# A six-layer decoder in one kernel: softplus order in the Mamba stage, fewer matmuls in cross attention, and the exponent ahead of the last tile's sums in the product-key experts

## The edit

Mamba: ScalarE's softplus steps for the next chunk move one or two scan steps earlier, TensorE's four `softsum` parts stand together behind step 6, and centring, squares, inverse root and gating move by one step. Cross attention: the input of the stage is no longer centred by a matmul (it comes out of a layer norm); normalised context and input are interleaved in `cn` so that one matmul makes a sequence's values where there were two; the residual is added by VectorE (`add_input`) and no more by a matmul. Experts: `exponent` stands ahead of the last `totals`, and ScalarE waits for that tile's sums (`d3`) before its last exponentials.

```diff
                         if s == 2 and not last:
                             xdbl(i + 1, 1 - q)
-                        if s == 4 and not last:
+                        if s == 3 and not last:
                             dtp(i + 1)
...
-                        if s == 7 and not last:
-                            softsum(i + 1, 1 - q, 0)
-                            softsum(i + 1, 1 - q, 1)
-                        if s == 8 and not last:
-                            softsum(i + 1, 1 - q, 2)
-                        if s == 9 and not last:
-                            softsum(i + 1, 1 - q, 3)
-                        if s == 11 and not first:
+                        if s == 6 and not last:
+                            for part in range(4):
+                                softsum(i + 1, 1 - q, part)
+                        if s == 10 and not first:
                             centre(i - 1, i + 1 if last else i + 2)
...
                         decays(i, s)
-                        if s == 0 and not (isinstance(i, int) and i < 2):
-                            rsqrt(i - 2)
                         if s == 3 and not last:
                             silus(i + 1, 1 - q)
-                        if s == 5 and not last:
+                        if s == 4 and not last:
                             rows(i + 1)
+                        if s == 6 and not last:
+                            absolutes(i + 1)
                         if s == 7 and not last:
-                            absolutes(i + 1)
+                            exponential(i + 1)
+                            for h in range(HALF):
+                                relu(i + 1, h)
                         if s == 8 and not last:
-                            exponential(i + 1)
-                            relu(i + 1, 0)
+                            lost_part(i + 1)
                         if s == 9 and not last:
-                            relu(i + 1, 1)
-                        if s == 10 and not last:
-                            lost_part(i + 1)
-                        if s == 11 and not last:
                             logarithm(i + 1, 1 - q)
                         if s == 12 and not last:
                             step_copy(i + 1, 1 - q)
+                        if s == 14 and not first:
+                            squares(i - 1)
                         if s == 15 and not first:
-                            squares(i - 1)
+                            rsqrt(i - 1)
...
-                        if s == 14:
+                        if s == 13:
                             gated(i, q, 0)
...
-        cn = st.two("cn", [128, 2, CH])
+        cn = st.two("cn", [128, SEQ, 2, S])
...
                     PE.done(pe.matmul(pX[u][:, 0, :], g["cen"][:], cin[u][:], start=True, stop=True), u, "cenC")
-                    PE.done(pe.matmul(pX[u][:, 1, :], g["cen"][:], xs[u][:], start=True, stop=True), u, "cenL")
...
-                    for k in range(2):
-                        mm = pe.matmul(pX[u][k * S:(k + 1) * S, 2 + b // 4, (b % 4) * 128:(b % 4 + 1) * 128],
-                                       cn[u][:, k, b * S:(b + 1) * S], W["xwkv"][:, 128:256], start=True, stop=True)
-                    return mm
+                    return pe.matmul(pX[u][:, 2 + b // 4, (b % 4) * 128:(b % 4 + 1) * 128],
+                                     cn[u][:, b, :, :].rearrange("p k t -> p (k t)"), W["xwkv"][:, 128:256], start=True, stop=True)
...
-                    pe.matmul(pX[u][:, 3, :], g["cen"][:], xs[u][:], start=True, stop=False)
-                    PE.done(pe.matmul(pX[u][:, 3, :], wo[:], ao[u][:], start=False, stop=True), u, "out")
+                    PE.done(pe.matmul(pX[u][:, 3, :], wo[:], ao[u][:], start=True, stop=True), u, "out")
...
-                    for k, n in enumerate("CL"):
-                        await_(act, PE, u, it, "cen" + n)
-                        A_.done(act.activation(sq[u][:, k, :], pX[u][:, k, :], ACT.Square), u, "sq" + n)
+                    await_(act, PE, u, it, "cenC")
+                    A_.done(act.activation(sq[u][:, 0, :], pX[u][:, 0, :], ACT.Square), u, "sqC")
+                    await_(act, V_, u, it, "xs")
+                    A_.done(act.activation(sq[u][:, 1, :], xs[u][:], ACT.Square), u, "sqL")
...
-                    await_(act, PE, u, it, "out")
-                    A_.done(act.activation(sq[u][:, 0, :], pX[u][:, 3, :], ACT.Square, bias=cb[:]), u, "sqo")
+                    await_(act, V_, u, it, "xo")
+                    A_.done(act.activation(sq[u][:, 0, :], xo[u][:], ACT.Square), u, "sqo")
...
+                def add_input(it, u):
+                    await_(dve, PE, u, it, "out")
+                    V_.done(dve.scalar_tensor_tensor(xo[u][:], pX[u][:, 3, :], cb[:], xs[u][:], ALU.add, ALU.add), u, "xo")
+
                 def norm(it, u):
                     await_(dve, A_, u, it, "rs")
-                    V_.done(dve.scalar_tensor_tensor(g["resid"][:, cols(it * 2 + u)], pX[u][:, 3, :], cb[:],
-                                                     rs[u][:, 0, :], ALU.add, ALU.mult), u, "norm")
+                    V_.done(dve.tensor_tensor(g["resid"][:, cols(it * 2 + u)], xo[u][:], rs[u][:, 0, :], ALU.mult), u, "norm")
...
                     if A:
                         guard(it, u)
                         normalise(it, u, "C")
+                    if Bm:
+                        add_input(jt, v)
+                    if A:
                         normalise(it, u, "")
...
                         totals(it, u, 2)
+                        exponent(it, u)
                         totals(it, u, 3)
-                        exponent(it, u)
...
+                    if c == TILES - 1:
+                        await_(act, P_, u, it, "d3")
                     await_(act, PE, v, jt, f"g{c}")
```

More of the change, by code:

```diff
@@ L522, in _ @@
                 over_chunks(act, body)
-                rsqrt(NCH - 2)
                 squares(NCH - 1)
@@ L770, in cross @@
         st = Stage(nc, ctx, "x",
-                   pe="cenC cenL varC varL kC qk msC ms v sim pT av out vout",
+                   pe="cenC varC varL kC qk msC ms v sim pT av out vout",
                    act="sqC sqL lnC rsC lnL rsL sqkC gkC sqk gq gk lnkC rskC lnk rsk vs exp pT av sqo ln rs",
-                   dve="xs hatC affC hatL affL gdC gd knC qn mb mask max sub sum rec pn norm",
+                   dve="xs hatC affC hatL affL gdC gd knC qn mb mask max sub sum rec pn xo norm",
                    pool="")
@@ L787, in cross @@
         pr, pT = st.two("pr", [128, SEQ, 128]), st.two("pT", [128, 2, CH])
-        ao = st.two("ao", [128, CH])
+        ao, xo = st.two("ao", [128, CH]), st.two("xo", [128, CH])
         s_cin = [st.sem(f"cin{u}") for u in range(2)]
@@ L822, in context_keys @@
                     await_(pe, V_, u, it, "affC")
-                    PE.done(pe.matmul(pX[u][:, 0, :], W["xwkv"][:, 0:128], cn[u][:, 0, :], start=True, stop=True), u, "kC")
+                    PE.done(pe.matmul(pX[u][:, 0, :], W["xwkv"][:, 0:128], cn[u][:, :, 0, :], start=True, stop=True), u, "kC")
                 def queries_keys(it, u):
                     await_(pe, V_, u, it, "affL")
-                    pe.matmul(pX[u][:, 2, :], W["xwq"][:], cn[u][:, 1, :], start=True, stop=True)
-                    PE.done(pe.matmul(pX[u][:, 3, :], W["xwkv"][:, 0:128], cn[u][:, 1, :], start=True, stop=True), u, "qk")
+                    pe.matmul(pX[u][:, 2, :], W["xwq"][:], cn[u][:, :, 1, :], start=True, stop=True)
+                    PE.done(pe.matmul(pX[u][:, 3, :], W["xwkv"][:, 0:128], cn[u][:, :, 1, :], start=True, stop=True), u, "qk")
                 def context_norms(it, u):
@@ L1013, in hat @@
                     await_(dve, A_, u, it, "rs" + n)
-                    V_.done(dve.tensor_tensor(cn[u][:, k, :], pX[u][:, k, :], rs[u][:, k, :], ALU.mult), u, "hat" + n)
+                    x = xs[u][:] if k else pX[u][:, k, :]
+                    seq = lambda t: t.rearrange("p (b t) -> p b t", t=S)
+                    V_.done(dve.tensor_tensor(cn[u][:, :, k, :], seq(x), seq(rs[u][:, k, :]), ALU.mult), u, "hat" + n)
                     await_(dve, V_, u, it, "hat" + n)
-                    V_.done(dve.tensor_scalar(cn[u][:, k, :], cn[u][:, k, :], (W["gx"], W["gl"])[k][:], (W["bx"], W["bl"])[k][:],
+                    V_.done(dve.tensor_scalar(cn[u][:, :, k, :], cn[u][:, :, k, :], (W["gx"], W["gl"])[k][:], (W["bx"], W["bl"])[k][:],
                                               ALU.mult, ALU.add), u, "aff" + n)
@@ L1104, in experts @@
                    dve="xs top best hm0 z rz f0 l0 hm1 f1 l1 f2 l2 f3 l3 w0 w xo norm",
-                   pool="d0 pairs d1 bx d2 d3 nb")
+                   pool="d0 pairs d1 bx d2 nb d3")
         PE, A_, V_, P_, pX = st.PE, st.ACT, st.DVE, st.POOL, st.pX
```

## The computation

```python
x = layernorm(x + mamba(x))            # block 1
x = layernorm(x + cross(ctx, x, mask)) # block 2
x = layernorm(x + experts(x))          # block 3
# mamba: u = silu(conv(x W_in)); dt, B, C = u W_x;  dt = softplus(dt W_dt + b)
#        h_t = exp(dt_t A) h_(t-1) + dt_t u_t B_t;  y = h C + u D;  out = (y silu(z)) W_o
# cross: xn = layernorm(ctx); ln = layernorm(x); q = ln W_q
#        k, v = split(concat([xn W_kv, ln W_kv]))
#        out = softmax(mask(rms(q) rms(k)^T)) v W_out + b_out     # 2 heads of 64
# experts: the 8 best keys of 64 on each of two halves, their 64 pair sums, the 8 best of those;
#        w = silu(x . down[idx]) * softmax(scores); sum of w * up[idx], plus a gated MLP
```

## Baseline

| | us | PE busy | DVE busy | ACT busy | POOL busy | PE clock |
|---|---|---|---|---|---|---|
| median of three runs | 2826.13 | | | | | |
| profiled execution, its own time | 2827.05 | | | | | |
| its span | 2825.0 | 2328.8 | 1892.1 | 1688.8 | 1092.6 | 0.916 |
| 0 to 1040 (Mamba) | 1040 | 818.87 | 839.34 | 628.33 | 823.12 | 0.88 |
| 1040 to 1400 (cross attention) | 360 | 291.44 | 190.27 | 224.18 | 0.00 | 0.91 |
| 1470 to 2140 (experts) | 670 | 549.05 | 420.92 | 425.72 | 235.81 | 0.93 |

### Profiler output for the unedited kernel

The page is one execution under the profiler, slowest core; times in us unless marked ns, Lnnn a source line. Parts: engine busy times, 40 slices in busy tenths (PEclk is TensorE's granted clock), DMA queues, the critical chain, the costliest instruction groups (busy, mean ns, idle before and its releaser), DMA issues. The chain is left out here.

```text
span 2825.0 us, 28084 instructions
## 1 busy us (share of the span) xinstructions
PE 2328.8 (82%) x8116; PEld 994.1 (35%) x8116; DVE 1892.1 (67%) x3399; ACT 1688.8 (60%) x2443; POOL 1092.6 (39%) x468
## 2 busy tenths in 40 slices
PE   5787888888788588888678888888788877999998
PEld 2222222222222134444344444444333344444443
DVE  2888888888888845555366666766455535666665
ACT  3665666666666466666466655666488765444444
POOL 2888989889898800000144444434200000000000
PEclk9788998989888889999799999999899989999999
DMA  4565556555564210000000000000100030000000
GB/s 113 115 131 113 116 113 132 112 120 115 118 134 108 61 36 12 11 11 7 0 1 1 0 0 0 0 0 0 35 0 0 0 120 1 12 8 11 7 11 11
DMA packets 65527, 133.97 MB, mean 47 GB/s; under 512 B 16896, under 2 KB 18240, under 8 KB 65344
## 3 DMA queue, kind: packets, MB, share of 16 engines
q1 hardware_dynamic: 65472, 133.30, 20.3%
HBM read 60.90 MB, written 5.24 MB: 23 GB/s over the span
## 5 line engine op out<-in xcount | busy, mean ns | idle before, releaser
L537 POOL TENSOR_TENSOR dbu<-rep,bcs 128x1024 f32<-128x1024 f32 x256 | 603.3, 2387 | 58.7 <-DMA rep<-dtd 58.6
L1154 POOL TENSOR_TENSOR f_total<-f_S 128x2048 f32<-128x2048 f32 x64 | 230.9, 3618 | 741.3 <-ACT f_S L1294 488.2
L338 PE MATMUL pY<-hc,add 128*32 128x512 f32 x1024 | 305.8, 692 | 156.4 <-POOL hc L546 88.4
L610 DVE TENSOR_TENSOR_SCAN dA<-dA,dbu 128x1024 f32<-128x1024 f32 x160 | 365.1, 2282 | 26.2 <-ACT dA L408 15.3
L408 ACT ACTIVATE dA<-rep,nega 128x504 f32<-128x504 f32 x512 | 326.5, 669 | 51.2 <-DVE hs L610 44.2
L1761 PE MATMUL g_ps<-g_xs,gw_w 128*128 128x512 f32 x576 | 271.6, 594 | 0.5 <-ACT g_rs L1835 0.5
L1343 DVE SCALAR_TENSOR_TENSOR f_val<-f_total,f_best,f_val 128x512 f32<-128x512 f32 (+1 forms) x256 | 177.2, 748 | 138.7 <-ACT f_val L1273 138.7
L546 POOL TENSOR_TENSOR hc<-hs,bcs 128x1024 f32<-128x1024 f32 x96 | 226.4, 2358 | 93.2 <-DVE hs L610 93.0
L610 DVE TENSOR_TENSOR_SCAN hs<-dA,dbu 128x1024 f32<-128x1024 f32 x96 | 218.9, 2281 | 19.0 <-ACT dA L408 19.0
L1206 PE MATMUL f_ps<-eye,f_val 128*128 128x128 f32 x1024 | 150.9, 311 | 89.9 <-DVE f_hm L1314 78.9
L1822 ACT ACTIVATE g_sa<-g_ps,gw_b 128x512 f32<-128x512 f32 x144 | 98.7, 685 | 204.5 <-PE g_ps L1761 203.7
(11 more groups left out here) (304 smaller groups left out, 4135.6 us busy)
## 6 DMA issues: line engine op xcount, KB each, us to landing
rep<-dtd SPq DMA_DIRECT2D x512, 128.0 KB, 2.4
bcs<-rows_out SPq DMA_DIRECT2D x128, 256.0 KB, 6.2
xin<-in_xT SPq DMA_DIRECT2D x16, 256.0 KB, 8.0
xre<-in_xT SPq DMA_DIRECT2D x16, 256.0 KB, 2.6
x_cin<-in_ctxT SPq DMA_DIRECT2D x16, 256.0 KB, 2.5
e_cT<-in_ctxT SPq DMA_DIRECT2D x16, 256.0 KB, 3.2
e_cr<-in_ctxrow SPq DMA_DIRECT2D x16, 256.0 KB, 3.6
out<-g_res SPq DMA_DIRECT2D x16, 256.0 KB, 2.0
```

The costliest lines, as they stand in the source:

```text
L338: mm = pe.matmul(pY[c4 * BLKD:(c4 + 1) * BLKD, h, :], add4[:], hc[s % 4][:, j, :], start=False, stop=(qd == QUADS - 1), skip_group_check=True)
L537: pool.tensor_tensor(dbu[s % 4][:], rep[cp % 2][:, :, 1, :], bcs[q][:, qd, None, 0, :].to_broadcast([128, 2, CH]), ALU.mult).then_inc(s_db ...
L610: dve.tensor_tensor_scan(flat(dA[k] if here else hs[pool_before(s) % 2]), flat(dA[k]), flat(dbu[s % 4]), 0.0, ALU.mult, ALU.add).then_inc( ...
L1154: P_.done(pool.tensor_tensor(grid(total[c][:]), S_[u][:, 0, t, 0:ROWS].unsqueeze(3).to_broadcast([128, PKH, ROWS, NK]), S_[u][:, 1, t, :]. ...
```

## Forecast, written ahead of the run

No engine is saturated where the change acts; a chain of waits paces each of three stages. Gains of 57 (Mamba), 57 (experts) and 14 (cross attention) make 128 us from 2826, so 2698 us, range 2655 to 2740.

## Timing with the edit

The kernel now needs 4.6% less time.

The changed kernel takes 2698.82 us (median of four runs, 2695.83 to 2699.54) against 2827.32 us for the kernel before (four runs, 2824.11 to 2829.41): a ratio of 0.9544, 95% interval 0.9528 to 0.9561. The forecast was 2698 us.

A forecast was written before the change was run, and what follows sets the result against it.

The forecast's parts named there:

- the step product's wait: Mamba: VectorE's step product waits about 4.1 us a chunk for TensorE's softplus sums; earlier sums save 15 x 4.1 = 62 us.
- forecast a loss of 5 us: Mamba: of 19.0 us of scans waiting for decays some may go, some come back; 57 us counted instead of 62.
- forecast 57 us: Experts: with the exponent between GpSimd's two tiles of sums, ScalarE's exponentials start 3.6 us earlier, 16 x 3.6 = 57 us.
- forecast 14 us: Cross attention: shorter values free TensorE when ScalarE's square ends, 0.9 us earlier in each of 16 slots, 14 us.
- The forecast fear of a lower clock: Cross attention: a lower TensorE clock from less work could take back the 14 us.
- The strongest way to the other side: Mamba stalls 6 us a chunk, cross attention's clock falls: 96 us and more lost, end near 2870 us; slower 0.03.
- the ring of state products: Mamba: four state products, stalled 6 us a chunk if TensorE is parked at the sums.

## Afterwards

### Why the prediction was right

The changed kernel took 2698.8 us against 2827.3, and 2698 were forecast. That the total came this close is partly luck. The main causes were forecast: in Mamba VectorE no longer waits for the softplus sums (77.4 to 16.6 us), and in the experts ScalarE waits far less for the exponent (68.9 to 12.9 us). But in cross attention the reason was wrong, and in Mamba a gain and a loss that were not forecast hid each other.

**Mamba: the step product's wait (forecast 62 us, measured 60.8).** Once a chunk VectorE multiplies the next chunk's step, the softplus, with its input; this is the step product, and it needs four sums by TensorE. The prediction said that it waits about 4.1 us a chunk for them and that sums taken earlier remove this. The wait fell from 77.4 to 16.6 us, and the 16.6 are the first chunk. With the softplus order alone the stage ended at 923.2 us, against 985.7 before and 927.4 with everything.

The prediction named ScalarE's earlier logarithm and TensorE's sums taken together behind step 6 as one cause. They are two, and both are needed. With the sums put back behind the state sums (TensorE's sums of a scan step's products) of steps 7, 8 and 9, the stage ended at 990.9 and the step product waited 106.4 us: nothing was left of the gain, although the logarithm stayed early. With ScalarE's old order and the sums together it waited 54.1 us; the stage ended at 936.5, only 9 us later than with everything, because VectorE's norm, of which the next paragraph tells, took 35 us less there. So the main cause of Mamba's gain is the place of the sums in TensorE's queue, worth 90 us of wait against the full change: behind step 6 they no longer stand behind state sums that wait for GpSimd's products. ScalarE's earlier logarithm is worth 37.5 us of wait more.

**Mamba: the rest (forecast a loss of 5 us, measured two larger terms).** The prediction saw 19.0 us in which the scans wait for ScalarE's decays and counted 5 us of loss in all, as some of this might go and some come back. Both groups of scans together waited 34.3 us for decays before and 7.0 after, a gain of 27. Against it stands VectorE's norm, the product of a chunk's result with its inverse root at the end: 0.73 us on average before, 2.97 us after, 36 us more busy time. With a copy of one SBUF operand in its place, which leaves out the multiplication and took 0.68 us, the stage became 21.1 us shorter, and the scans waited 17.8 us for decays again. So the norm's collision with GpSimd cost the path 21 us, and some 11 of the 27 us were only time that the long norm took first.

The collision came from a shift in time: the norm's code is the same. In thirteen chunks before it arrived 2.13 to 2.22 us into a GpSimd product of 2.36 us and went ahead of the next product; in a fourteenth it came at 1.90 us, went ahead too and took 1.00 us. After, it arrived 1.52 to 1.98 us into one in thirteen chunks and waited for the end of the next product; in the one chunk where it came at 2.20 it took 0.71 us. The prediction did not look at what the norm reads while GpSimd works.

The Trainium skill, "SBUF — State Buffer", section "Who interferes with whom", says that a VectorE instruction with two SBUF inputs contends with a GpSimd instruction that reads SBUF, and that the later one blocks until the first has finished. The trace agrees that the norm with two inputs waits (2.97 us) and that a copy with one input and an accumulator does not (0.68 us). It agrees also where the norm was short: it ended some 0.55 us behind the end of the GpSimd product that it met, and the next product took 2.80 us and not 2.36. It differs in one point: the norm that began at 502.54 waited also for a product that began only at 503.02.

**Experts (forecast 57 us, measured 53.1).** The prediction said that GpSimd forms 3.6 us of sums before an exponent whose input is ready, and that ScalarE's exponentials wait for it. ScalarE's wait fell from 4.41 to 0.89 us in one slot and from 68.9 to 12.9 us in all. The kernel before with this one move took 2774.0 us, and the stage 588.1 instead of 642.9. The size was off by 4 us because the filling of the pipeline gained less: the first norm of the stage came 84.2 us after the stage ahead before and 81.9 after, 2.2 us earlier where two slots should have given 7; the other 14 slots gained 3.6 us each (38.37 to 34.74). VectorE's first selection now also meets GpSimd's last sums (1.42 for 0.75 us), which costs nothing here, since ScalarE's chain is longer: from the first exponential to the norm it is 13.4 us in both.

**Cross attention (forecast 14 us, measured 15.8): right size, wrong cause.** The prediction said that one matmul for a sequence's values in place of two halves is shorter, so that TensorE is free 0.9 us earlier for the variance of the output. This step failed: 14 full matmuls took 1.73 us and 28 halves 1.75, and with the halves put back in the changed kernel the stage took 380.7 us, no more than the 384.9 of the change. The variance does start 0.9 us earlier. What the timelines show in its place is that the output's centring, about 1 us, no longer stands ahead of the values, which start 1.61 us behind ScalarE's copy of the attention output and not 2.57; the prediction had set that aside. No run put this centring back alone, so this cause is read and not tested.

The other dropped centring, of the stage's input, gave nothing where the granted clock was full: from the norm of one slot to ScalarE's first logarithm of the next it is 4.31 to 4.43 us before and 4.25 to 4.38 after. In slots where the clock fell in that stretch it took 6.04 us before, at 0.72, and 4.91 to 5.22 after, at 0.81 to 0.86; what the centring has in that is open.

The forecast fear of a lower clock came true in part: the granted clock in the stage was 0.91 before and 0.89 after. The same code of this stage took 400.7 and 393.2 us at 0.91 and 0.93, so this stage's gain is sure only by the slot, 22.6 to 21.6 us at the full clock in both kernels, and not to 8 us in its sum.

The Trainium skill, "TensorEngine Tiling (Array Packing)", section "Key Properties", says that different tiles of the array can load and multiply in parallel. The equal times of 28 half and 14 full matmuls agree with it.

**The strongest way to the other side** was that TensorE, parked at the sums, stalls the ring of state products. It did not: VectorE's products waited 0.9 us for TensorE in the whole stage, and the waits listed for GpSimd's are for VectorE's scans and for transfers.

### What to carry to other kernels

When an engine's result is late, look at what stands ahead of it in the producing engine's queue, not only at when its inputs are ready: with the inputs early and the queue unchanged this stage gained nothing. Small work that others wait for goes ahead of large work that nobody needs yet, as the 0.24 us exponent ahead of 3.6 us of sums. When one part of a change is taken back, read the waits too and not only the end: 9 us at the end of Mamba stood for 37.5 us of wait, as another instruction became shorter. After a move of many steps, compare the mean time of instructions that were not changed; one that grew can show a collision, which the profile books here as busy time and not as a wait.

### What the runs showed of the hardware

- A VectorE instruction with two SBUF operands beside GpSimd took 2.97 us on average for 0.73, and ended about 0.55 us behind a GpSimd product's end each time. That was the product it met, or the next one. In all kernels with this norm it went ahead of the next product wherever it arrived 2.05 us or more into one, and nowhere at 1.84 us or less; from 1.88 to 1.98 us both happened. What decides there, and why a product that starts later can go first, was not tried.
- Scans and products with one operand in PSUM took the same time before and after (2.28 and 1.22 us), beside GpSimd's work in both.
- Two matmuls with 64 output rows took as long as one with 128 (1.75 us for 28, 1.73 for 14).
- Cross attention with the same instructions differed by 7.5 us between two kernels, with the granted clock at 0.91 and 0.93.
